# Two attentions with feed-forwards in one kernel: the order of late values and output in the first, and the last feed-forward written out

## The diff under test

All four late values of the next batch come ahead of the output in the first attention's loop, and the wait at its end leaves out the values. In the last attention's last batch, the norms, transposes and copies of batches 0 to 2 of the feed-forward are made (steps 0, 9 and 27 on VectorE; 6, 15 and 31 on TensorE and ScalarE), into a tile `hTF` for all batches. The feed-forward is written out; the first gate and up of a batch go ahead of the down of the batch before it, and the fourth batch's norm is made at its beginning.

```diff
-LATE_BEFORE, LATE_AFTER = LATE_VALUES[:TILES // 2], LATE_VALUES[TILES // 2:]
+LATE_BEFORE, LATE_AFTER = LATE_VALUES, LATE_VALUES[:0]
...
+FFN_NORM_STEPS, FFN_TURN_STEPS = (NORM_STEP, 9, 27), (SMALL_TURN_STEP, 15, 31)
 def before_ffn(n):
-    return ["hT"] * (n == SMALL_TURN_STEP)
+    return [f"hT{k}" for k in range(B - 1) if FFN_TURN_STEPS[k] == n]
...
-FFN_NAMES = [f"{w}{f}" for f in range(HT) for w in "gu"]
+FFN_TURN, FFN_OUT = "turn", "out"
+def ffn_order():
+    order = []
+    for b in range(B):
+        for f in range(HT):
+            order.append((b, f))
+            if f == 0 and b == 1:
+                order.append((B - 1, FFN_TURN))
+            if f == 0 and b > 0:
+                order.append((b - 1, FFN_OUT))
+    return order + [(B - 1, FFN_OUT)]
...
-        hidF = yT[:, 0:HT, :]
-        siluF = yT[:, HT:2 * HT, :]
+        def hidF(b, f):
+            return yT[:, 2 * HT if f == 0 and b % 2 else f, :]
+        def siluF(b, f):
+            return yT[:, 2 * HT + 1 if f == 0 and b % 2 else HT + f, :]
...
             def operands_ready(s, b):
-                copied(s, b, [f"q{h}" for h in range(HEADS)] + [f"v{k}" for k in range(2 * TILES)])
+                copied(s, b, [f"q{h}" for h in range(HEADS)])
                 pe.wait_ge(s.latents.sem, s.latents.at(b, 1))
...
-            with pe.Fori(0, B - 1) as b:
-                ffn(F1, b, True)
-            ffn(F2, 0, False)
+            for b, what in ffn_order():
+                if what == FFN_TURN:
+                    turn_rows_of_ffn(F1, b)
+                elif what == FFN_OUT:
+                    ffn_out(F1, b)
+                else:
+                    if what == 0:
+                        (C2 if b < B - 1 else F1).work.wait_copied(pe, 0, f"hT{b}")
+                    product(F1, 0, f"g{b}.{what}", Wf[:, what * P:(what + 1) * P], hTF[:, b, :])
+                    product(F1, 0, f"u{b}.{what}", Wf[:, HID + what * P:HID + (what + 1) * P], hTF[:, b, :])
...
             def first_ffn(n):
-                norm_at(F0, 0, f_step, n, NORM_STEP, X[:, 0:TILES, :])
+                for k in range(B - 1):
+                    if n == FFN_NORM_STEPS[k]:
+                        spread_of(F0, 0, f_step, tiles_of(X, k))
+                    if n == FFN_NORM_STEPS[k] + NORM_WAIT:
+                        if k > 0:
+                            C2.work.wait_ready(dve, 0, f"hT{k - 1}")
+                        normalised(F0, 0, k, tiles_of(X, k), H).then_inc(F0.normed.sem, 1)
...
+            spread_of(F0, 0, f_step, tiles_of(X, B - 1))
             f_step.end()
-            with dve.Fori(0, B - 1) as b:
-                s, step = F1, Steps(F1, b)
-                layernorm(s, b, step, 0, batch(X, b + 1), H).then_inc(s.normed.sem, 1)
-                ffn(s, b, batch(X, b))
-                step.end()
-            ffn(F2, 0, batch(X, B - 1))
+            for b, what in ffn_order():
+                if what == FFN_OUT:
+                    name = f"out{b}"
+                    F1.work.wait_ready(dve, 0, name)
+                    v.tensor_tensor(tiles_of(X, b), tiles_of(X, b), tokens(F1, name), ALU.add).then_inc(free(F1, name), 1)
+                elif what != FFN_TURN:
+                    F1.work.wait_copied(dve, 0, f"g{b}.{what}")
+                    name = f"u{b}.{what}"
+                    F1.work.wait_ready(dve, 0, name)
+                    v.tensor_tensor(hidF(b, what), bank(F1, name)[:, :], siluF(b, what), ALU.mult
+                                    ).then_inc(free(F1, name), 1)
+                    if b == 0 and what == 0:
+                        C2.work.wait_ready(dve, 0, f"hT{B - 2}")
+                        normalised(F0, 0, B - 1, tiles_of(X, B - 1), H).then_inc(F0.normed.sem, 1)
```

More of the change, by code:

```diff
@@ L331, in expert_names, with ffn_names @@
     return names
-FFN_NAMES = [f"{w}{f}" for f in range(HT) for w in "gu"]
+FFN_TURN, FFN_OUT = "turn", "out"
[9 more added lines that the diff above has]
+    return order + [(B - 1, FFN_OUT)]
+def ffn_names():
+    names = []
+    for b, what in ffn_order():
+        names += ([f"hT{b}"] if what == FFN_TURN else [f"out{b}"] if what == FFN_OUT else
+                  [f"g{b}.{what}", f"u{b}.{what}"])
+    return names
 def small_following(products):
@@ L445, in program @@
              ("fits", [P, CHOICES, ROUTED], F32), ("base", [P, CHOICES, ROUTED], F32)])
-        M, Wv, latN, Wo, latH, latL, piece, cos, rot, sin, W1La, b2s, _, EH, EL, WfI, Wf = shared(
+        M, Wv, latN, Wo, latH, latL, piece, cos, rot, sin, W1La, b2s, _, EH, EL, WfI, Wf, hTF = shared(
             [("M", [P, HEADS, P], F32), ("Wv", [P, HEADS * HD_A], F32), ("latN", [P, T], F32R),
@@ L454, in program @@
              ("EH", [P, 2, T], F32R), ("EL", [P, 2, T], F32R)],
-            [("WfI", [P, 3 * HID], I32), ("Wf", [P, 3 * HID], F32)])
+            [("WfI", [P, 3 * HID], I32), ("Wf", [P, 3 * HID], F32), ("hTF", [P, B, T], F32)])
         identf = sb("identf", [P, P])
@@ L613, in program @@
         C0, C1, C2 = small_phases("c", M1.work, PLAIN, before_ffn, 1, 9, 1, CHOICES)
-        F0 = Stage.first("f", C2.work, step=(3, 0))
-        F1 = F0.then(1, C2.work.then(1, FFN_NAMES + ["hT", "out"]))
-        F2 = F1.then(B - 1, F1.work.then(B - 1, FFN_NAMES + ["out"]))
+        F0 = Stage.first("f", C2.work, norms=B, normed=(B, 0), step=(3 * B, 0))
+        F1 = F0.then(1, C2.work.then(1, ffn_names()))
         def w1_low_part(e):
@@ L758, in _ @@
                 sp.dma_start(dst, src).then_inc(loaded_f, 16)
-            def store(s, b, to):
-                s.work.wait_copied(sp, b, "out")
-                rows = bass.ds(to * TILES, TILES)
+            for b in range(B):
+                F1.work.wait_copied(sp, 0, f"out{b}")
+                rows = slice(b * TILES, (b + 1) * TILES)
                 sp.dma_start(out.rearrange("(t p) c -> p t c", p=P)[:, rows, :], X[:, rows, :]).then_inc(stored, 16)
-            with sp.Fori(0, B - 1) as b:
-                store(F1, b, b)
-            store(F2, 0, B - 1)
             sp.wait_ge(stored, 16 * B)
@@ L883, in _, with norms_of_ffn @@
                     gather(b, k)
-            stage((C0, C1, C2), 1, F0, 1, NORM_STEP)
-            with pool.Fori(0, B - 1) as b:
-                inverse_root(F1, b, 0)
+            def norms_of_ffn(n):
+                for k in range(B - 1):
+                    if n == FFN_NORM_STEPS[k]:
+                        inverse_root(F0, 0, k)
+            stage((C0, C1, C2), 1, F0, 0, NORM_STEP, norms_of_ffn)
+            inverse_root(F0, 0, B - 1)
         @block.tensor
@@ L1374, in before_third, with turn_rows_of_ffn @@
                 small_values(C0, 0, CWv)
+            def turn_rows_of_ffn(s, b):
+                pe.wait_ge(F0.normed.sem, F0.normed.at(0, b + 1))
+                name = f"hT{b}"
+                s.work.wait_free(pe, 0, name)
+                for i in range(TILES):
+                    last = pe.transpose(work[s.work.bank(name)][:, i * P:(i + 1) * P], H[:, i, :], identf[:, :])
+                last.then_inc(s.work.ready.sem, 1)
             def first_ffn(n):
-                if n == SMALL_TURN_STEP:
-                    turn_h(F0, 0)
+                for k in range(B - 1):
+                    if n == FFN_TURN_STEPS[k]:
+                        turn_rows_of_ffn(C2, k)
@@ L1379, in _, with ffn_out @@
             small_attention((C0, C1, C2), third_products, PLAIN, CWv, CWo, before_third, first_ffn)
-            C2.work.wait_copied(pe, 0, "hT")
             pe.wait_ge(ffn_weights, 1)
-            def ffn(s, b, is_next):
+            def ffn_out(s, b):
                 for f in range(HT):
[L1387 to L1393, removed]
+                    s.work.wait_copied(pe, 0, f"u{b}.{f}")
+                name = f"out{b}"
+                s.work.wait_free(pe, 0, name)
@@ L1394, in ffn @@
                 for i in range(TILES):
                     for f in range(HT):
-                        last = pe.matmul(work[s.work.bank("out")][:, i * C:(i + 1) * C],
-                                         hidF[:, f, i * P:(i + 1) * P],
+                        last = pe.matmul(work[s.work.bank(name)][:, i * C:(i + 1) * C],
+                                         hidF(b, f)[:, i * P:(i + 1) * P],
                                          Wf[:, 2 * HID + f * C:2 * HID + (f + 1) * C], start=f == 0, stop=f == HT - 1)
@@ L1399, in ffn @@
                 last.then_inc(s.work.ready.sem, 1)
-                if is_next:
-                    s.work.wait_copied(pe, b, "hT")
-            with pe.Fori(0, B - 1) as b:
-                ffn(F1, b, True)
-            ffn(F2, 0, False)
+            for b, what in ffn_order():
[8 more added lines that the diff above has]
+                    product(F1, 0, f"u{b}.{what}", Wf[:, HID + what * P:HID + (what + 1) * P], hTF[:, b, :])
@@ L1613, in first_ffn @@
             def first_ffn(n):
-                if n == SMALL_TURN_STEP:
-                    copy(F0, 0, "hT", hT[:, :])
+                for k in range(B - 1):
```

(9 more changed lines are left out.)

## The program it belongs to

```python
x = x + _L0_attn_ref(_layernorm(x), w_kv_down, w_kv_up, w_q, w_out)   # 16 heads of 64, from a latent of 128
x = x + _L0_ffn_ref(_layernorm(x), ...)                               # small attention, then 8 experts, top 2
x = x + _L1_attn_ref(_layernorm(x), Wq, Wk, Wv, Wo, bo)               # small attention, 16 heads of 8
x = x + _L1_ffn_ref(_layernorm(x), w_gate, w_up, w_down)

def _L0_attn_ref(x, ...):
    latent_kv = x @ w_kv_down
    k, v = split(latent_kv @ w_kv_up)
    y = softmax(causal(q @ k.T * scale)) @ v      # per head
    return y @ w_out
def _L1_ffn_ref(x, ...):                          # hidden width 384, weights int / 127
    h = silu(x @ wg.T) * (x @ wu.T)
    return h @ wd.T
```

## Where the time went without the edit

| | |
|---|---|
| time, median of 3 runs (lowest to highest) | 1181.2 us (1176.45 to 1181.27) |
| the profiled execution: its time / its span | 1179.02 us / 1177.3 us |
| busy: PE / DVE / ACT / POOL | 82% / 75% / 50% / 45% |
| chain that ended last: PE / DVE / issue | 51% / 33% / 9% |
| outputs of the first attention in the chain (start, us) | 158.74, 7.41; 275.36, 7.41; 392.48, 9.04; 523.72, 7.15 |
| VectorE on one norm at 1134.59: statistics until 1136.36, normalising 1137.48 to 1138.59 | 1.77 us and 1.11 us |
| transposes of a batch / copy of them by ScalarE, at 1140.21 and 1140.85 | 0.60 us / 0.60 us |
| span of the feed-forward on PE | 1132.66 to 1173.83 us |

### Its profile

The page is one execution under the profiler, slowest core; times in us unless marked ns, Lnnn a source line. Parts: engine busy times, 40 slices in busy tenths (PEclk is TensorE's granted clock), DMA queues, the critical chain, the costliest instruction groups (busy, mean ns, idle before and its releaser), DMA issues.

```text
span 1177.3 us, 20201 instructions
## 1 busy us (share of the span) xinstructions
PE 970.4 (82%) x6324; PEld 642.8 (55%) x6324; DVE 887.4 (75%) x2260; ACT 585.4 (50%) x1036; POOL 532.0 (45%) x903
## 2 busy tenths in 40 slices
PE   5899989998999898867888888645951888889887
PEld 3477767776777676643444445224940534444444
DVE  3879977997899689978898978841213989888833
ACT  3467746774677464703444444523520345445542
POOL 2088728872887287912323323217326323222320
PEclk9999999999999998968898988756985789888999
DMA  5000000000000000460313031003214331313000
GB/s 146 1 1 2 1 1 0 0 0 1 0 0 0 19 1 1 116 180 17 86 33 92 26 94 56 1 10 47 61 52 109 68 92 35 88 42 110 4 9 27
DMA packets 60662, 47.97 MB, mean 41 GB/s; under 512 B 14332, under 2 KB 56992, under 8 KB 60576
## 3 DMA queue, kind: packets, MB, share of 16 engines
q1 hardware_dynamic: 57888, 42.40, 13.4%
q0 software_dynamic: 2688, 4.54, 2.4%
HBM read 33.70 MB, written 12.58 MB: 39 GB/s over the span
## 4 chain that ended last, share of the span: by engine, by line
PE 51%; DVE 33%; issue 9%; ACT 3%; DMA 2%; POOL 2%; SPq 0%; DVEq 0%; POOLq 0%; ACTq 0%
PE scores L939 8%; DVE MX L1709 7%; PE work L901 7%; PE values L961 7%; PE work L910 6%; PE values L975 4%; PE scores L935 3%; DVE sums L1756 3%; PE work L1088 3%; PE scores L940 3%; PE values L1299 2%; DVE QS L1733 2%; DVE MX L1705 2%; DVE yT L1752 2%; PE work L912 1%
## 5 line engine op out<-in xcount | busy, mean ns | idle before, releaser
L1447 ACT ACTIVATE PS<-scores 128x512 f32<-128x512 f32 x320 | 187.3, 599 | 187.7 <-PE scores L935 185.2
L814 POOL TENSOR_SCALAR_AFFINE_SELECT PS<-PS 128x256 f32<-128x256 f32 (+1 forms) x320 | 123.4, 389 | 310.9 <-ACT PS L1447 309.1
L806 POOL TENSOR_TENSOR PL<-full,PH 128x512 fp32r<-128x512 f32 x160 | 205.8, 1286 | 29.3 <-POOL full L794 29.0
L1709 DVE TENSOR_REDUCE MX<-work 128x1 f32<-128x512 f32 (+2 forms) x384 | 177.4, 504 | 45.8 <-PE work L912 44.7
L910 PE MATMUL work<-KS,QS 72*128 72x512 bf16 (+3 forms) x512 | 152.5, 340 | 47.6 <-DMA KS<-k_pieces 17.5
L935 PE MATMUL scores<-QS,KS 108*128 108x384 bf16 (+3 forms) x512 | 134.9, 327 | 20.6 <-ACT PS L1447 10.7
L1422 ACT ACTIVATE full<-scores 128x512 f32<-128x512 f32 x160 | 95.5, 597 | 110.2 <-PE scores L940 109.2
L1701 DVE CUSTOM_DVE_ANT_0 work<-work,causal 128x128 f32<-128x128 f32 (+3 forms) x256 | 119.9, 500 | 28.0 <-PE work L910 26.1
L794 POOL TENSOR_SCALAR_AFFINE_SELECT PH<-PH 128x256 fp32r<-128x256 f32 (+1 forms) x160 | 61.0, 381 | 143.1 <-ACT PH L1423 142.7
L1756 DVE RECIPROCAL sums<-sums 128x128 f32<-128x128 f32 x128 | 120.5, 942 | 0.0
L912 PE MATMUL work<-causal,identb 128*128 128x128 bf16 x512 | 108.1, 241 | 0.0
(11 more groups left out here) (206 smaller groups left out, 2045.0 us busy)
## 6 DMA issues: line engine op xcount, KB each, us to landing
QS<-q_pieces SPq DMA_DIRECT2D x96, 96.0 KB
KS<-k_pieces SPq DMA_DIRECT2D x96, 96.0 KB
k_pieces<-piece SPq DMA_DIRECT2D x40, 128.0 KB, 2.4
q_pieces<-piece SPq DMA_DIRECT2D x24, 128.0 KB, 2.4
W<-in_w SPq DMA_DIRECT2D x1, 2048.0 KB, 8.2
exp_out<-sums SPq DMA_DIRECT2D x8, 256.0 KB, 2.3
rows_home<-yT SPq DMA_DIRECT2D x4, 256.0 KB, 2.3
out<-X SPq DMA_DIRECT2D x4, 256.0 KB, 2.3
```

The source lines that it names most:

```text
L806: nc.gpsimd.tensor_tensor(PL[:, n % P_RING, :], full[:, n % FULL_RING, :], PH[:, n % P_RING, :].bitcast(F32), ALU.subtract).then_inc(s.low ...
L814: nc.gpsimd.affine_select(blocks, blocks, [[0, blocks.shape[1]], [1, P]], ALU.is_ge, nought, base=0, channel_multiplier=-1).then_inc(s.cau ...
L1447: nc.scalar.activation(PS[:, n % PS_RING, :], st[n % ST_BANKS][:, :], ACT.Exp, scale=HD_S ** -0.5).then_inc(s.probs.sem, 1)
L1709: last = v.tensor_reduce(MX[:, g % 2, i, h % GROUP:h % GROUP + 1], src[:, c:c + w], AX_X, ALU.max, negate=True)
```

## Forecast, written ahead of the run

The prediction took TensorE and VectorE to bound the kernel in turn; +1 us (first attention), +2.7 (last attention batch) and -6.0 (feed-forward) sum to -2.3, slightly more if a starting bank wait goes: about 1178.5 us, range 1171 to 1185.

## Measured

The kernel now needs 0.76% more time.

The changed kernel takes 1185.15 us (median of 9 runs, 1181.1 to 1196.5) where the kernel before takes 1176.45 us (9 runs, 1170.22 to 1181.27, the three told of ahead among them): the ratio is 1.0076 with a 95% interval of 1.0045 to 1.0108. It is slower by some 9 us.

The account below looks back on a forecast made before the run.

Parts of the forecast that it names:

- The output starts about 4.1 us later, for the bank: First attention, each turn: the output waits for the first late value's bank, starting at about 279.5 instead of 275.36.
- The output then takes 7.41 us as before and ends at 286.9, so that a turn loses 0.3 us: First attention: output length unchanged, ending at 286.9 against next scores at 286.67 before; +0.3 us per turn, +1 in all.
- the strongest way to slower: First attention: a 5 us pause drops the clock, three turns cost 4 us each, ending at 1189 us; slower chance 0.13.
- The 3.9 us behind the output go: First attention, each turn: value products and the wait for their remainders, 1.7 and 2.2 us, leave the place behind the output.
- The last attention batch grows by 2.7 us: Last attention batch: two more norms of about 2.9 us each, two transposes and two 0.6 us copies add +2.7 us.
- the norm between the maxima: Last attention batch, step 9: a norm of about 2.9 us falls where VectorE runs maxima without a pause.
- The other one: Last attention batch: a second norm of about 2.9 us falls behind the last maximum, where VectorE is idle.
- The feed-forward gets 6.0 us shorter: Feed-forward: 41.2 us falls to 35.2, with a last down wait of 1.05 and stalls of 0.8 us; -6.0 us.
- +1 us: First attention: the sum over its three turns of +0.3 us each, as the prediction counted it.

## Review

### Why the prediction was wrong

The main cause of the measured loss is the bank (one of four shared PSUM buffers) that the first attention's output waits for. With four late values ahead of it and four banks in turn, the output takes over the bank of the first late value, which VectorE frees only behind its divisions. In the changed kernel TensorE stands 5.05 us there in each of three turns, and the output behind it takes 9.4 to 10.0 us, where before it took 7.4 us in two turns and 9.0 in the third. When the subtraction that frees the bank was moved ahead of the last divisions, and nothing else, the changed kernel went from a ratio of 1.0076 to 0.9927 (0.9899 to 0.9954), and the late values without the feed-forward part from 1.0040 to 0.9875.

The steps of the prediction, one by one:

- **The output starts about 4.1 us later, for the bank (the mechanism right, the size too small).** In the second turn it started 110.55 us behind the turn's first scores instead of 105.30, so 5.25 us later. Over the three turns that makes 15.4 us, some 3 us more than three times 4.1. The excess may come from VectorE's later start into the turn: the residual, which adds the output to the input, is now its last work of a turn, and the first maximum came 3.9 us behind the scores instead of 1.7. No run tested that.
- **The output then takes 7.41 us as before and ends at 286.9, so that a turn loses 0.3 us (the step that failed).** The outputs took 10.0, 9.60 and 9.40 us; the granted clock in the first was 0.72, and TensorE had stood 5 us ahead of it. The prediction named this as the strongest way to slower, from the one output of 9.04 us before, and gave slower only 13%. The traces bear that way out. Behind pauses of 1.2 us, with the subtraction moved, all six outputs took 7.41 us; behind 2.5 us, with the late values in their old order, six of twelve in four traces took 7.41 us and six took 8.9 to 9.0; behind 5 us, in the changed kernel and with the late values alone, all six took 9.4 us or more. The Trainium skill, "TensorE: Matmul & The Clock Gate", section "Why this matters for your kernels", advises against idle gaps between bursts of matmuls, as the clock falls to half behind them; these six outputs agree. In the trace of the change the three turns cost 8.3 us more than in that of before, not 1: 5.1 us are slower outputs (29.0 us instead of 23.9) and some 3 us the later starts. With the late values alone they cost 6.8 us. Three turns in the old order took between 351.4 and 355.3 us in four traces, so the loss of the change is 4.7 to 8.6 us, by which of these it is measured.
- **The 3.9 us behind the output go (right).** The scores start while the output's last matmuls drain. With the bank freed early, this gain is left, and the turns are 10.4 to 11.6 us shorter than before in all.
- **The last attention batch grows by 2.7 us (the second step that failed).** It grew by 8.2 us in the trace of the change, and 2.7 is less than one of its own terms, as the norm between the maxima was put at its busy time of 2.9 us. That norm cost 3.7, by a copy of maxima that came 35.07 us behind the batch's first scores and, with the norm moved behind the maxima, 31.33 us as before. The other one was called free, as VectorE was idle there. But a norm is a chain through three engines; it took 4.9 us to the end of the transposes, in a stretch where TensorE no longer makes maxima and goes through its steps faster. TensorE waited 2.5 us, and in two of three traces then ran at half clock for a while; in the third, that of the whole change with the subtraction moved, it stayed at 1.00 and the batch took 51.64 us. With both norms behind the maxima the batch took 48.84 us, 2.8 to 6.3 us less than with one between them. That the transposes at step 37 instead of 31 gain anything is not shown: 52.79 us lies between the 51.64 and the 55.11 us with step 31.
- **The feed-forward gets 6.0 us shorter (right in its mechanism, a little small).** It was 7.1 us: one round of gate, up and down took 7.8 us and not 8.2 (1162.07 to 1169.89), and the stall around the fourth batch's norm was 0.2 us and not 0.8, while the last down waited 1.41 us and not 1.05.

The feed-forward half alone came to a ratio of 1.0016 (0.9987 to 1.0044): its gain of 7.1 us and the 8.2 us of the attention batch cancel. So the part of the loss that is clear of noise lies in the first attention, where the prediction had written +1 us; the batch took away the gain that was to outweigh it.

Moving the subtraction removed pause and half clock together. The two traces of the whole change, with and without that move, give their sizes: the three pauses differ by 11.5 us (15.2 against 3.7) and the three outputs by 6.8 us (29.0 against 22.2), together 18.3 of the 18.7 us between the turns. That the longer pause brings the half clock about is read from the traces (at 1.00 up to the pause, 0.50 behind it) and from the count above; no run was made to hold one of them fixed. What decides behind a pause of 2.5 us, where both clocks occur in the same code, is open.

### What to carry to other kernels

When buffers are handed out in the order of a list, moving work ahead in that list also changes whose buffer each later piece waits for: look up the name as many places ahead as there are buffers, and who frees it and behind what. A pause of TensorE has to be priced with the slower matmuls behind it; ask what the clock does in the rows with the longest pauses, and take more than one trace before a part is priced to a few us. And work put where its engine is idle is only free if the whole chain through it ends before its reader comes by, and if no engine in that chain holds up its own other work while it waits.

### What the runs showed of the hardware

- Going back to the beginning of VectorE's loop in the first attention takes long when nothing hides it. In the changed kernel the residual ends at 177.64 and the first instruction of the next turn starts at 180.40, 2.76 us later, with nothing to wait for that the profile shows; in two other turns, one of them of the whole change with the subtraction moved, the gap was 2.74 and 2.70 us. Behind the third turn of the changed kernel, where the loop ends, it was 0.48 us. Before the change this gap lay in the wait for the first maxima and could not be seen. The Trainium skill, "Advanced Engine Details and Errata", section "Control Flow Timing", has about 51 ns for a branch and 108 ns for one with a comparison; the gap here is far longer, and no run tells how it divides between the jump and the instructions behind it. TensorE's loop in the feed-forward of the kernel before showed no gap: the next products began at 1143.95, before the down's end at 1144.12.
- Two stretches with the same wait of 1.68 us for GpSimd's masks differ in clock: with the second norm at step 9 and the turn at step 37, half clock followed; with the norms at 27 and 34 the clock stayed at 1.00 from 1119 to 1136. The wait of 2.5 us for the third norm's rows was followed by half clock in two traces and by 1.00 in a third, with the same instructions around it. One pause alone did not decide it.
